# Deformable convolution and binary convolution on one core: border rows scaled whole, TensorE's loop over images written out, the last residual added from PSUM, and another order at the head of the second layer

**Profile.** The page is one execution under the profiler, slowest core; times in us unless marked ns, Lnnn a source line. Parts: engine busy times, 40 slices in busy tenths (PEclk is TensorE's granted clock), DMA queues, the critical chain, the costliest instruction groups (busy, mean ns, idle before and its releaser), DMA issues. The chain is left out here.

```text
span 4026.4 us, 92518 instructions
## 1 busy us (share of the span) xinstructions
PE 3661.3 (91%) x37696; PEld 2372.1 (59%) x37696; DVE 3504.4 (87%) x2752; ACT 2418.8 (60%) x4971; POOL 570.8 (14%) x416
## 2 busy tenths in 40 slices
PE   3799899989999999999999999899999999748998
PEld 1466566666666666666666666566666666513333
DVE  2799899988999899989998899889998999747776
ACT  4666666666666666666666666666666665234554
POOL 0011111101111111111111111011111111104334
PEclk9999999999999999999999999999999999969999
DMA  4454555445555455445555554455555543235553
GB/s 136 106 115 105 106 122 120 104 106 113 123 115 105 106 121 118 90 99 120 123 105 106 124 121 102 105 116 120 115 105 109 107 95 64 46 145 200 201 200 137
DMA packets 319395, 470.67 MB, mean 117 GB/s; under 512 B 37580, under 2 KB 243148, under 8 KB 314200
## 3 DMA queue, kind: packets, MB, share of 16 engines
q0 software_dynamic: 95168, 197.15, 27.3%
q1 hardware_dynamic: 223224, 265.09, 21.8%
q10 hardware_dynamic: 544, 2.10, 0.1%
HBM read 262.60 MB, written 67.41 MB: 82 GB/s over the span
## 5 line engine op out<-in xcount | busy, mean ns | idle before, releaser
L982 DVE TENSOR_TENSOR pv<-val,wsum 128x2048 f32<-128x2048 f32 x800 | 1811.7, 2285 | 11.4 <-PE ps_add L791 11.2
L791 PEld LDWEIGHTS ps_add<-ident,pv 128*128 128x128 f32 x12800 | 1398.5, 141 | 326.9 <-issue 217.7
L791 PE MATMUL ps_add<-ident,pv 128*128 128x128 f32 x12800 | 1523.8, 275 | 40.6 <-DVE pv L982 32.1
L746 PE MATMUL ps_om<-xdw,omw 128*32 128x256 f32 x13824 | 882.6, 389 | 123.4 <-ACT hat L579 109.6
L746 PEld LDWEIGHTS ps_om<-xdw,omw 128*32 128x32 f32 x13824 | 394.6, 110 | 429.6 <-ACT hat L579 121.2
L470 POOL DMA_DIRECT2D wsum<-prod x192 | 226.0, 1255 | 2683.6 <-DVE wsum L935 2683.6
L577 ACT ACTIVATE hat<-ps_om,omb 128x256 f32<-128x256 f32 x576 | 274.9, 477 | 534.6 <-PE ps_om L746 533.5
L935 DVE TENSOR_TENSOR prod<-hat,mwy 128x1536 f32<-128x1536 f32 (+1 forms) x384 | 525.7, 1397 | 54.8 <-DMA wsum<-prod 39.5
L542 ACT ACTIVATE tri<-tri,gn_tri 96x512 f32<-96x512 f32 (+3 forms) x812 | 473.5, 646 | 6.1 <-DMA tri<-in_zeros_dram 0.6
L921 DVE TENSOR_TENSOR mwy<-hat,msk 128x768 f32<-128x768 f32 x288 | 274.7, 954 | 221.4 <-ACT hat L591 221.2
L581 ACT ACTIVATE msk<-ps_om,omb 128x256 f32<-128x256 f32 x288 | 136.7, 475 | 378.0 <-PE ps_om L746 375.1
(11 more groups left out here) (115 smaller groups left out, 2606.3 us busy)
## 6 DMA issues: line engine op xcount, KB each, us to landing
wsum<-prod POOLq DMA_DIRECT2D x160, 768.0 KB, 6.9
tri<-in_x_dram SPq DMA_DIRECT2D x725, 128.0 KB, 2.9
win<-in_x_dram SPq DMA_DIRECT2D x144, 256.0 KB, 3.3
xres<-in_x_dram POOLq DMA_DIRECT2D x128, 256.0 KB, 8.9
x<-xres SPq DMA_DIRECT2D x128, 256.0 KB, 4.1
out_dram<-c_x SPq DMA_DIRECT2D x31, 1024.0 KB, 4.2
c_x<-x SPq DMA_DIRECT2D x30, 1024.0 KB, 5.2
c_box<-box_d SPq DMA_DIRECT2D x8, 2048.0 KB, 9.5
```

The source lines that it names most:

```text
L746: mm = nc.tensor.matmul(ps_om[G * q:G * q + G, (par + i) % 2, 0:TOK], omw[:, h, comp, :], xdw[:, j % 2, h, q, :], start=h == 0, stop=h == ...
L791: mm = nc.tensor.matmul(ps_add[:, tb, c, :], pv[:, (j + uv) % PBUF, c, P * tb:P * tb + P], consts["ident"][:, :], start=uv == 0 and c % 4 ...
L982: nc.vector.tensor_tensor(pv[:, (j + uv) % PBUF, :, :].rearrange("p c (r w) -> p c r w", w=W), val[:, :, SR * j + u:SR * j + u + SR, v:v + ...
```

**Timings so far.**

| what | before |
|---|---|
| time, median of 3 | 4032.91 us (4030.8 to 4037.29) |
| profiled execution, its own time | 4028.21 us |
| its span | 4026.4 us |
| TensorE busy (matmul) | 3661.3 us (91%) |
| VectorE busy | 3504.4 us (87%) |
| ScalarE busy | 2418.8 us (60%) |
| 1390 to 1810 us: TensorE, VectorE, ScalarE busy of 420 us | 399.20, 388.10, 270.74 us |
| the other bursts on `tri`: 8 and 16 activations at the end of a step | 5.76 and 7.99 us |
| 2 activations of 128x1024 on `win`, from SBUF | 2.36 us |
| last step's projection on TensorE | from 3506.56 us, 9.27 us |
| SyncE's load of the constant for the flag, and the matmul behind it | issued 3533.46 us, starts 3535.37 us |
| layer 1: first DMA; first `middle`; first `outside` | 3548.02; 3573.72; 3598.30 us |
| layer 1, from 3620 to 4026 us: TensorE and VectorE busy | 352.09 and 286.12 us |

**Reference program.**

```python
# layer 0: deformable convolution on the group-normalised input
xdw    = depthwise_3x3(gn(x)) + dw_b
om     = xdw @ om_w + om_b                 # 2 offsets and 1 mask for 9 taps and 32 groups
value  = gn(x) @ vp_w + vp_b
# each tap takes value bilinearly at (pixel + tap + offset), times its mask; sum over the taps
x = x + sampled_sum @ op_w
# layer 1: binary convolution on the group-normalised result
alpha = mean(abs(kernel), axis=(0, 1, 2))
beta  = mean(abs(gn(x)), axis=channels)    # then a 3x3 box sum over the pixels, / 9
x = x + conv3x3(sign(gn(x)), sign(kernel)) * box(beta) * alpha + bias
```

**Change tried.** Six edits. `normalise_tri` scales both halves and the border row in one activation for each block of channels, and writes zeros over the outside row with one more; TensorE's images are written out instead of looped; for the last step VectorE adds the residual straight from PSUM to rows that SyncE has loaded into `win`; a constant of ones is made once by VectorE; layer 1's head runs its first units ahead of the kernel's means, and the next image's box sums stand one unit later; `store_beta` is one DMA for each half and the box is spread in two halves.

```diff
+                def normalise_tri(n, j, h, qps):
...
                     for c in range(CB):
-                        for p0, p1, q0, q1, r0, r1 in parts:
-                            v = tri_of(n, j, h)[p0:p1, c, q0:q1, r0:r1, :]
-                            last = nc.scalar.activation(v, v, ACT.Identity, bias=gn_tri[p0:p1, j % 2, 2 * c + 1, h:h + 1],
-                                                        scale=gn_tri[p0:p1, j % 2, 2 * c, h:h + 1])
-                    last.then_inc(tri_normed, 1)
+                        v = tri_of(n, j, h)[0:KROWS, c, 2 * qps[0]:2 * qps[-1] + 2, :, :]
+                        last = nc.scalar.activation(v, v, ACT.Identity, bias=gn_tri[0:KROWS, j % 2, 2 * c + 1, h:h + 1],
+                                                    scale=gn_tri[0:KROWS, j % 2, 2 * c, h:h + 1])
+                    outside = None
+                    if j == 0 and 0 in qps:
+                        outside = tri_of(n, j, h)[0:32, :, 0, 0, :]
+                    elif j == STEPS - 1 and 1 in qps:
+                        outside = tri_of(n, j, h)[64:KROWS, :, Q - 1, SR - 1, :]
+                    if outside is not None:
+                        last.then_inc(tri_scaled, 1)
+                        act.wait_ge(tri_scaled, 2 * CH * n + (0 if j == 0 else CH) + h + 1)
+                        last = nc.scalar.activation(outside, outside, ACT.Copy, scale=0.0)
+                    last.then_inc(tri_normed, len(qps))
...
                         if k == 8 and more:
                             keep_scales(n2, j2)
-                            for qp in range(2):
-                                normalise_tri(n2, j2, 0, qp)
+                            normalise_tri(n2, j2, 0, (0, 1))
...
-                for u in range(PJ_UNITS):
-                    keep_x2(STEPS * NI - 1, u, at + BACK_UNITS + u, u % 2)
...
-                steps_of_images(pe, step)
+                for n in range(NI):
+                    for j in range(STEPS):
+                        step(n, j, (n, j) == (0, 0), (n, j) == (NI - 1, STEPS - 1))
...
-                statistics(NI - 1, STEPS - 1)
+                at = unit(NI - 1, STEPS - 1, "project3", NI) + 1 + BACK_UNITS
+                dve.wait_ge(last_x, 16 * Q)
+                dve.wait_ge(x2_stored, 16 * Q * (STEPS * NI - 1))
+                for u in range(PJ_UNITS):
+                    oh, tb = u // 2, u % 2
+                    v = xres[:, oh, 2 * tb:2 * tb + 2, :].rearrange("p q t -> p (q t)")
+                    dve.wait_ge(bg_full, at + u + 1)
+                    nc.vector.tensor_tensor(v, ps_bg[:, u % 2, :],
+                                            win[:, oh, 2 * tb:2 * tb + 2, :, :].rearrange("p q r w -> p (q r w)"), ALU.add)\
+                        .then_inc(bg_free, 1)
+                    dve.wait_ge(bg_free, at + u + 1)
+                    nc.vector.bn_stats(bs2[:, oh, 2 * (STEPS - 1) + tb, :], v).then_inc(stats2, 1)
...
-                sp.dma_start(ones[:, :], w_dram["mean256"]).then_inc(loaded, 16)
-                sp.wait_ge(loaded, 16)
...
-                    for i in range(BLOCKS):
-                        r0 = 1 + BW // W * (BLOCKS * half + i)
-                        sp.dma_start(beta_d[n % 2:n % 2 + 1, r0:r0 + BW // W, 1:1 + W],
-                                     beta[32 * i:32 * i + 1, half, :].rearrange("p (r w) -> p r w", w=W)).then_inc(beta_stored, 16)
+                    r0 = 1 + BLOCKS * BW // W * half
+                    sp.dma_start(beta_d[n % 2, r0:r0 + BLOCKS * BW // W, 1:1 + W].rearrange("(i r) w -> i r w", i=BLOCKS),
+                                 beta[0:P:32, half, :].rearrange("i (r w) -> i r w", w=W)).then_inc(beta_stored, 16)
...
+                mean_size(0, 0)
                 pe.wait_ge(kern_step, KERN_STEPS)
                 middle(0)
-                pe.wait_ge(alpha_kept, 1)
-                for oh in range(CH):
-                    for i in range(2):
-                        mm = nc.tensor.matmul(ps_b[:, 0, oh:oh + 1], alpha[:, C * i + P * oh:C * i + P * oh + P],
-                                              mean256[:, 0:1], start=i == 0, stop=i == 1)
-                mm.then_inc(alpha_full, 1)
-                pe.wait_ge(scale_made, 1)
-                for half in range(2):
-                    mean_size(0, half)
-                for i in range(UNITS * NI):
+                mean_size(0, 1)
+                middle(1)
+                outside(0)
+                kernel_sizes()
+                middle(2)
+                outside(1)
+                kernel_means()
+                for i in range(2, UNITS * NI):
+                    n, u = i // UNITS, i % UNITS
                     if i + 1 < UNITS * NI:
                         middle(i + 1)
                     outside(i)
-                    if i // UNITS + 1 < NI and i % UNITS in (2, 4):
-                        mean_size(i // UNITS + 1, i % UNITS // 2 - 1)
+                    if n + 1 < NI and u in mean_at(n):
+                        if (n, u) == (0, mean_at(0)[0]):
+                            pe.wait_ge(scale_made, 1)
+                        mean_size(n + 1, mean_at(n).index(u))
...
-                        if n == 0 and u == 2:
-                            box_sums(0)
                         if u == 0:
                             planes(n, CHUNKS - 1)
-                        elif n + 1 < NI:
+                        if n == 0:
+                            combine(i)
+                        if i == 1:
+                            box_sums(0)
+                            make_scale()
+                        if u > 0 and n + 1 < NI:
                             if u <= CHUNKS:
                                 signs(n + 1, u - 1)
-                            if u == 5:
+                            if u == 6:
                                 box_sums(n + 1)
                             if u >= 5:
                                 planes(n + 1, u - 5)
-                        combine(i)
+                        if n > 0:
+                            combine(i)
```

More of the change, by code:

```diff
@@ L284, in layer0 @@
         tri_loaded, tri_normed = [sem("tri_loaded0"), sem("tri_loaded1")], sem("tri_normed")
-        gn_spread = sem("gn_spread")
+        gn_spread, tri_scaled = sem("gn_spread"), sem("tri_scaled")
         bg_full, bg_free = sem("bg_full"), sem("bg_free")
@@ L299, in layer0 @@
         x2_stored, over_done, aggr2 = sem("x2_stored"), sem("over_done"), sem("aggr2")
-        mv_kept = sem("mv_kept")
+        mv_kept, last_x, last_added = sem("mv_kept"), sem("last_x"), sem("last_added")
         WL = 16 * 10
@@ L418, in step @@
                     if last:
+                        sp.wait_ge(bg_full, step_unit(n, j, NI))
+                        for q in range(Q):
+                            r0 = QR * q + SR * j
+                            sp.dma_start(win[:, :, q, :, :], x_v[n][:, :, r0:r0 + SR, :]).then_inc(last_x, 16)
                         store_x2(*previous(*previous(n, j)))
@@ L482, in _ @@
                             add_residual(*previous(n, j), unit(n, j, "project3", NI) + 1)
-                add_residual(NI - 1, STEPS - 1, unit(NI - 1, STEPS - 1, "project3", NI) + 1 + BACK_UNITS + PJ_UNITS)
             def loads_before(n, j, part):
@@ L524, in normalise @@
                     last.then_inc(win_normed, 1)
[L526 to L538, removed]
-                    for c in range(CB):
-                        for p0, p1, q0, q1, r0, r1 in parts:
-                            v = tri_of(n, j, h)[p0:p1, c, q0:q1, r0:r1, :]
-                            last = nc.scalar.activation(v, v, ACT.Identity, bias=gn_tri[p0:p1, j % 2, 2 * c + 1, h:h + 1],
-                                                        scale=gn_tri[p0:p1, j % 2, 2 * c, h:h + 1])
-                    last.then_inc(tri_normed, 1)
@@ new lines, in normalise_tri @@
+                def normalise_tri(n, j, h, qps):
+                    for qp in qps:
+                        if tri_of(n, j, h) is tri_first:
+                            act.wait_ge(tri_first_loaded[qp], 16 * tri_loads(j, qp))
+                        else:
+                            act.wait_ge(tri_loaded[qp], 16 * (tri_loads_before(n, j, h, qp) + tri_loads(j, qp)))
+                    for c in range(CB):
+                        v = tri_of(n, j, h)[0:KROWS, c, 2 * qps[0]:2 * qps[-1] + 2, :, :]
[11 more added lines that the diff above has]
+                    last.then_inc(tri_normed, len(qps))
@@ L626, in _ @@
                 act.wait_ge(val_zero, 6)
-                for qp in range(2):
-                    normalise_tri(0, 0, 0, qp)
+                normalise_tri(0, 0, 0, (0, 1))
                 act.wait_ge(weights_loaded, WL)
@@ L636, in _ @@
                     keep_values(0, i, i, i % 2, 1)
-                for qp in range(2):
-                    normalise_tri(0, 0, 1, qp)
+                normalise_tri(0, 0, 1, (0, 1))
                 for u in range(DW_UNITS):
@@ L643, in _ @@
                 hats(0, 0, 1)
-                for qp in range(2):
```

(92 more changed lines are left out.)

**Estimate beforehand.** Layer 0, seven eighths of the span, was taken as bound by TensorE and VectorE, both nearly full. Terms of 48 + 13 + 9 + 15 = 85 us gave 3948, stated as 3952 us for overlap, 8 in 10 between 3918 and 3988.

**After the run.** The kernel now needs 3.9% less time.

The changed kernel takes 3879.86 us (median of 4, 3875.43 to 3881.24) where the kernel before took 4035.1 us beside it: a ratio of 0.9606 with a 95% interval of 0.9594 to 0.9619. That is 155 us less. The two profiled spans differ by 148.1 us, as the profiled execution of the kernel before (4028.21 us) was 6.9 us shorter than that median; what follows is laid out by these spans. The profiled execution of the changed kernel took 3880.13 us.

What follows compares the result with a forecast made beforehand.

Steps and rivals of the forecast that it cites:

- the wait that it named: Layer 0: TensorE stands for ScalarE, 12.9 us an image, longest 6.95 behind 20 activations scaling the border step; most should go.
- its main term: Layer 0's border scaling and loop turns: 6 us an image credited, 48 us in all.
- the discount for an overlap with VectorE: Layer 0: VectorE then sets the pace in part, so only 6 us an image is credited.
- The loop's turn: Layer 0, turn of TensorE's image loop: its 2.2 us go along with most of the 12.9 us an image.
- The rival: TensorE's written-out instructions arrive later, 3 us for each of 24 steps, 72 us; kernel ends at 4068 us; slower 0.03.
- The end of layer 0: Layer 0's tail: statistics end near 3517.5 us, 11 us earlier, and the constant's load of 1.9 us goes; 13 us.
- The head of layer 1: Layer 1's start: units 0 and 1 run in the 24.6 us between first `middle` and first `outside`; about 9 us.
- a discount for the low clock: Layer 1's head: filling the gap gives only about 9 us, as the clock there is low.
- Layer 1's steady part: Layer 1: box sums one unit later and one store for four end VectorE's 52.2 us wait for `beta` rows; 15 us.

**Why the prediction was wrong.**

The prediction said 3952 us, between 3918 and 3988, faster with a chance of 0.95. The kernel takes 3879.86 us, from 4035.1. The direction was right, and so was the wait that it named; its main term came out at half of what was measured.

- **The main cause: ScalarE's scaling of the border rows in many small activations held TensorE up, and most of TensorE's loss reached the end.** With the new scaling alone the kernel before went from 4034.5 to 3950.45 us, 84 of the 155 us. The prediction had found this wait (6.95 us of TensorE behind a burst of 20 activations, 12.9 us an image in all) and had rightly put the new burst at 5.4 us (5.2 by the trace). **The step that failed is the next one, the discount for an overlap with VectorE:** of 12.9 us and 2.2 us at the loop's turn, 15.1 an image, it credited 6 us, 48 us in all, because VectorE would then set the pace. No row bore out that size. Layer 0 gave 93.9 us: 9.3 us in the border step (the last of an image's four, behind the burst) of each of seven images, 4.3 us at each of five turns of the loop, 7.1 us at the start and 4.5 us in the last but one step of all, less some 4 us spread over the others. VectorE does set the pace in part, but for far less than was taken off: TensorE's waits for ScalarE's weights fell by 83.6 us and those at the turns by 13.0, and its waits for VectorE's products grew by 24.0 (23.5 to 47.5 us), a quarter of what went. VectorE had itself been waiting for weights, 23.3 us an image, and after the change 7.4.
- **A term was missing from the sum: the clock.** After its wait of 6.95 us TensorE worked at a granted clock of 0.63, and the next two groups of matmuls took 2.1 us more than they do at the full clock. The wait's row alone understates it: 6.95 + 2.1 + 2.29 (a second wait in the same step) - 1.41 (what is left of the first) = 9.9 us, and the step was 9.3 us shorter on the mean. Over layer 0 the same 35600 matmuls were busy for 16.8 us less (3221.41 to 3204.62 us). With the border rows scaled whole but in two halves, the wait is 2.2 to 2.4 us, slow work follows it in only two of seven images, and the kernel takes 3954.31 us.
- **The loop's turn, put at 2.2 us and folded into the 6 us an image,** was worth more for the same reason: at the turn that was looked at, TensorE stood 2.18 us and then ran at a granted clock of 0.58, 3.8 us in all. With TensorE written out alone the kernel takes 4019.4 us, 15 us less, and the first step of images 2 to 6 is 3.5 us shorter. The rival, that written-out instructions arrive later than looped ones at every step, did not happen: the steps between are 103.5 us before and 103.8 after on the mean.
- **The end of layer 0, added and summed unit by unit on VectorE, and the constant's load, 13 us:** 15.8 us. Right for the edits; the last projection also got 2.1 us shorter, at a granted clock of 1.00 for 0.77, which these edits did not bring. In two kernels that keep the old end and have the new scaling, the projection ran at 1.00 too, and the stretch from the last shifted products to the last statistics took 24.7 and 26.2 us, where the changed kernel takes 13.8: 11.0 to 12.4 us (11 predicted). What stands between it and layer 1's first load, the constant's load among it, gave 1.6 us (1.9 predicted).
- **The head of layer 1 (from the load of its convolution kernel to the first mean for image 2), 9 us:** 20.1 us, the second term that was sized too small. The prediction filled the gap between the first `middle` and the first `outside` with two units and took a discount for the low clock. In fact the first `outside` starts 33.2 us after the load of the kernel, where it was 50.3. It also passed over two parts. The kernel's half sums are kept in bfloat16, an edit that the diff shown above leaves out: with float32 put back the head is 3.1 us longer. And the box sums' later place, which it counted for the steady part alone, is worth 4.3 us here.
- **Layer 1's steady part, 15 us:** 18.3 us (15.1 in images 2 to 6, 3.2 from there to the end). About right in size, and its cause in part: with the box sums put back to their old place the kernel takes 3892.39 us, 12.5 us more, and VectorE waits 38.5 us for the rows again, from none. But with that wait there, images 2 to 6 are still 9.0 us shorter than before. What gave these 9.0 us among the single store and the other edits was not taken apart.

The two parts of layer 0 nearly add up: 74.5 us for the scaling alone and 12.9 for TensorE written out alone at the last reduction of layer 0, 87.4 against 93.9 for both. What the other 6.5 us are stays open; written out alone, the border steps had grown by 3.0 us, and with both edits they don't. Of layer 1's head, 12.7 us weren't taken apart.

In the window from 1390 to 1810 us of the kernel before TensorE was busy for 399.20 of 420 us, 95%, and the prediction read that as nearly full. The Trainium skill, "Trainium Kernel Development and Optimization", Reading a trace, calls matmul busy time a bad metric for how close a kernel is to its roofline, since matmuls are pipelined. The trace agrees that busy time is no measure of the work: the same 35600 matmuls of layer 0 took 3221.41 us of it before and 3204.62 after, as a part of them had run at the lower clock. Whether pipelining enters here no run shows.

**What to carry to other kernels.**

Where two engines are both over 90% busy and one feeds the other through short buffers, don't take half off the feeding engine's waits because the other will then set the pace. Take the time whole, and discount only as far as a row shows slack behind it: here 24 us came back as waits for the other engine, of 97 us that went. Add to a wait of several us of TensorE what its next matmuls lose by the clock, read from the same group with and without the wait. Before splitting an operation at a border, compare the shapes: eight pieces of 64 elements a partition cost ScalarE 3.5 us, and one activation of 256 that zeroes what a whole scaling spoils costs 0.42.

**What the runs showed of the hardware.**

- An activation of 32x64 took 436 ns, of 96x512 799 ns, of 96x1024 1234 ns: a piece of 64 elements a partition costs over half of one of 512.
- After TensorE stood 6.95 us the granted clock was 0.63 over the 5.6 us that followed, after 2.18 us at a loop's turn 0.58 over 3.4 us; after 2.17 us in another kernel the matmuls ran at their full speed (1.07 us for the 16 offsets, 2.73 for the depthwise sums), and in that same kernel after 2.41 us the depthwise sums took 4.43. So the length of the wait alone does not tell how much slow work follows.
- A turn of TensorE's hardware loop left it idle for 2.2 to 3.4 us, with nothing that it waited for in the records; with the images written out these waits are gone. Within an image, steps took 103.5 us looped and 103.5 written out.
